# Gathered columns of a graph layer in groups of up to four tiles instead of three, with a ring of four groups instead of five

## What was changed

The groups become wider and the ring holds fewer of them: four groups of up to four columns (16 slots of gathered rows) in place of five of up to three (15 slots). The masked rows have two groups of four slots in place of three groups of three. Nothing else is edited; the order of the groups, their places in the dense loop, the masks' waits and the sizes of the semaphore counts follow from these constants. A layer's 457 columns then make 130 groups (104 of four columns, 4 of three, 7 of two, 15 of one), where they made 166 (141 of three, 9 of two, 16 of one).

```diff
--- before.py
+++ after.py
@@ -105,7 +105,7 @@
 WIDTH = [sum(c > r for c in PLAN) for r in range(ROUNDS)]
 FIRST = [sum(WIDTH[:r]) for r in range(ROUNDS + 1)]
 STATIC = FIRST[ROUNDS]
-GC, RING_G = 3, 5
+GC, RING_G = 4, 4
 BY_ROUND = [(r, t, min(GC, WIDTH[r] - t)) for r in range(ROUNDS) for t in range(0, WIDTH[r], GC)]
 
 SPREAD = [(k + 0.5) / len(part) for part in ([g for g in BY_ROUND if g[2] > 1], [g for g in BY_ROUND if g[2] == 1])
@@ -120,7 +120,7 @@
 FIRST_SPAN = (58, 632)
 SUM_LAG = 6
 PARTS_AT = [0, 1, 3, 5, 7, 9]
-GM_RING = 3
+GM_RING = 2
 
 
 def quad_of(at):
```

## The computation

```python
def _pna_layer(h, src, dst, WM, bM, WU, bU, g_t, b_t, Wmix, bmix, g_o, b_o):
    msg = jnp.concatenate([h[src], h[dst]], axis=1) @ WM + bM
    deg = jax.ops.segment_sum(jnp.ones(src.shape[0], h.dtype), dst, num_segments=n)
    s = jax.ops.segment_sum(msg, dst, num_segments=n)
    mean, mean_sq = s / denom, jax.ops.segment_sum(msg * msg, dst, num_segments=n) / denom
    mx = jax.ops.segment_max(msg, dst, num_segments=n)
    mn = jax.ops.segment_min(msg, dst, num_segments=n)
    agg = jnp.concatenate([mean, mx, mn, std, var, s], axis=1)
    h_neigh = jnp.concatenate([agg, agg * amp, agg * att], axis=1)
    hu = (jnp.concatenate([h, h_neigh], axis=1) @ WU + bU) / sqrt(n)
    hm = leaky_relu(_batchnorm(hu, g_t, b_t) @ Wmix + bmix, 0.01)
    return relu(_batchnorm(hm + h, g_o, b_o)) + h

h = jnp.maximum(_layernorm(x), 0.0)      # x is 6250 x 64 float32
for i in range(4):                       # src and dst hold 206250 edges, sorted by dst
    h = _pna_layer(h, src, dst, WM[i], ...)
return x + h
```

## Where the time went without the edit

| what | value |
| --- | --- |
| time, median of 3 runs | 3728.47 us (3725.94 to 3728.63) |
| the profiled execution's own time; its span | 3731.13 us; 3729.4 us |
| busy: TensorE, VectorE, ScalarE, GpSimd | 81%, 81%, 49%, 61% of the span |
| gathers of left-over columns (line 952), all four layers | 1828, mean 1033 ns, 1887.4 us |
| greatest, least and sum of groups (lines 1533, 1534, 1538) | 664 each; 226.6, 223.7 and 346.1 us |
| masks (line 675) | 1828, mean 390 ns, 598.2 us |
| chain that ended last | issue 20%, GpSimd 13%, VectorE 12%, TensorE 10%, DMA 10%, ScalarE 4% |

### Its profile

The page is one execution under the profiler, slowest core; times in us unless marked ns, Lnnn a source line. Parts: engine busy times, 40 slices in busy tenths (PEclk is TensorE's granted clock), DMA queues, the critical chain, the costliest instruction groups (busy, mean ns, idle before and its releaser), DMA issues.

```text
span 3729.4 us, 84280 instructions
## 1 busy us (share of the span) xinstructions
PE 3035.2 (81%) x26848; PEld 1789.6 (48%) x26848; DVE 3025.6 (81%) x5957; ACT 1823.6 (49%) x4172; POOL 2278.4 (61%) x2221
## 2 busy tenths in 40 slices
PE   0045788888887799999978799999977899999976
PEld 0022444444446655555548455555556455555564
DVE  6599788888878798888878788888877888888875
ACT  3302344444444655555545555555545655555544
POOL 6401677777775077777762377777760577777650
PEclk9997899999999999999989899999999999999997
DMA  7001888878885166666671366656660565566640
GB/s 221 18 0 36 284 273 276 273 257 287 278 287 199 40 189 192 193 184 200 211 258 39 105 190 187 188 186 206 210 229 8 166 188 188 184 198 202 229 150 36
DMA packets 237982, 675.74 MB, mean 181 GB/s; under 512 B 83871, under 2 KB 101003, under 8 KB 234827
## 3 DMA queue, kind: packets, MB, share of 16 engines
q1 hardware_dynamic: 126673, 426.42, 34.6%
q0 software_dynamic: 78400, 192.26, 17.5%
q10 hardware_dynamic: 32618, 54.15, 4.2%
HBM read 523.47 MB, written 153.60 MB: 182 GB/s over the span
## 4 chain that ended last, share of the span: by engine, by line
issue 20%; POOL 13%; DVE 12%; PE 10%; DMA 10%; ACT 4%; DVEq 1%; ACTq 0%; POOLq 0%
POOL rows L952 12%; DMA rows<-table,lists 9%; PE bank L1988 4%; DVE scr L1461 2%; DVE accL L1538 2%; DVE scr L1470 2%; PE bank L1973 1%; PE bank L1902 1%; PE bank L1984 1%; ACT bank L656 1%; ACT scr L828 1%; DVE accL L1534 1%; POOL accL L995 1%; DVEq L411 1%; PE bank L1890 1%
## 5 line engine op out<-in xcount | busy, mean ns | idle before, releaser
L952 POOL DMA_INDIRECT rows<-table,lists x1828 | 1887.4, 1033 | 647.8 <-issue 522.2
L1902 PE MATMUL bank<-RE,split 125*64 125x482 bf16 x15600 | 1721.8, 370 | 41.9 <-ACT scr L632 39.4
L1902 PEld LDWEIGHTS bank<-RE,split 125*64 125x64 bf16 x15600 | 889.6, 111 | 776.2 <-ACT scr L632 49.3
L1890 PE MATMUL bank<-RE,split 127*64 127x482 bf16 x7800 | 916.3, 371 | 193.4 <-DVE scr L1470 167.1
L656 ACT ACTIVATE bank<-bank 128x964 f32<-128x964 f32 x624 | 576.2, 923 | 632.2 <-DVE scr L1461 621.0
L675 ACT ACTIVATE split<-rows,masks 128x128 f32<-128x128 f32 x1828 | 598.2, 390 | 551.1 <-DMA rows<-table,lists 295.6
L1890 PEld LDWEIGHTS bank<-RE,split 127*64 127x64 bf16 x7800 | 427.8, 110 | 601.9 <-DVE scr L1470 241.3
L1461 DVE TENSOR_TENSOR scr<-scr,bank 128x964 f32<-128x964 f32 x624 | 693.9, 1112 | 24.9 <-ACT scr L651 12.2
L1470 DVE TENSOR_TENSOR scr<-scr,bank 128x964 f32<-128x964 f32 x624 | 693.6, 1112 | 6.5 <-ACT bank L656 3.6
L1533 DVE TENSOR_TENSOR accL<-accL,rows 128x192 f32<-128x192 f32 (+2 forms) x664 | 226.6, 341 | 326.4 <-DMA rows<-table,lists 319.7
L1538 DVE TENSOR_TENSOR accL<-accL,split 128x384 f32<-128x384 f32 (+2 forms) x664 | 346.1, 521 | 40.7 <-ACT split L675 39.5
(11 more groups left out here) (291 smaller groups left out, 2666.3 us busy)
## 6 DMA issues: line engine op xcount, KB each, us to landing
RE<-ohd SPq DMA_DIRECT2D x395, 602.5 KB
RE<-by_chunk SPq DMA_DIRECT2D x130, 602.5 KB
ohd<-RE SPq DMA_DIRECT2D x130, 602.5 KB
rows<-table,lists POOLq DMA_INDIRECT x1828
left<-accL POOLq DMA_DIRECT2D x20, 1280.0 KB
dense_d<-scr ACTq DMA_DIRECT2D x104, 241.0 KB
split<-dense_d ACTq DMA_DIRECT2D x16, 625.0 KB, 6.4
table<-accL SPq DMA_DIRECT2D x18, 448.0 KB
```

The costliest lines, as they stand in the source:

```text
L952: nc.gpsimd.indirect_dma_start(ring[:, b * GC + k, :], None, table, bass.IndirectOffsetOnAxis(ap=lists[:, c:c + 1], axis=0)).then_inc(col_ ...
L1890: ins = nc.tensor.matmul(pair_bank(i, k)[half(k), 0:CH], split[0:NP + 2, k, q, 0:D], columns_of(k, NP + 2), start=q == 0, stop=q == 2)
L1902: ins = nc.tensor.matmul(SB[h * D:(h + 1) * D, 0:CH], split[0:NP, k, q, h * D:(h + 1) * D], columns_of(k, NP), start=k == 0 and q == 0, st ...
```

## Measured

Change in run time: +0.53%.

The changed kernel takes 3751.14 us (median of 4, 3740.98 to 3759.84), the kernel before 3728.55 us beside it. The ratio is 1.0053, with a 95% interval of 1.0033 to 1.0074: slower by about 22.6 us, or 0.5%. The profiled execution is the fastest of the four, so the trace shows the lower end of the loss: its span is 3739.1 us against 3729.4.

A forecast was written before the change was run, and what follows sets the result against it. The prediction took GpSimd's gathering to fill the stretch, with its wait for VectorE's freeing sum as the possible gain. From 3728 us it took off 18 for faster VectorE and added 5 for coarser groups: about 3715 us, range 3685 to 3760.

The forecast's parts named there:

- gathering fills the stretch: In layers one and two, GpSimd's gathers with their issue gaps fill the time; layer two has 76.86 of 100 us busy.
- GpSimd's wait for the sum which frees the slots: What can be gained is where GpSimd is held up by VectorE's slot-freeing sum, 79.9 us over four layers.
- the ring's window is about as long as before: In the ring of gathered rows, GpSimd can be 12 gathers ahead before and after, about 15 us.
- a faster VectorE wins back 16 to 20 of the 79.9 us: In GpSimd's waits for the freeing sum, a faster VectorE recovers a fifth to a quarter, 16 to 20 us.
- VectorE saves about 67 us: In the group sums and their like on VectorE, 432 instructions fewer save about 67 us of work.
- most of it is not on the path: Most of VectorE's saving only lengthens its wait for gathered rows, already 293.2 us, and does not move the end.
- coarser groups give back about 5 us: VectorE starts groups 1.2 us later and the ring holds fewer columns around one-column groups, costing about 5 us.
- the strongest way to the other side: Less slack around narrow groups, at chunk and layer ends: GpSimd's wait grows from 79.9 to 120 us, time about 3765 us.
- "Slower": The outcome that the whole kernel gets slower by over 0.2%, given a chance of 0.30.
- the two groups of masked rows: Named with the four-group ring as leaving less slack around narrow groups; together GpSimd's wait becomes 120 us, time about 3765 us.

## Looking back

### Why the prediction was wrong

The prediction forecast 3715 us, 13 us faster; the kernel took 3751.14 us, 22.6 us slower (ratio 1.0053, 1.0033 to 1.0074). The time lay within its range of 3685 to 3760 us, which covered both signs, but it moved the other way.

The main cause is the ring of gathered rows. GpSimd may gather a group only when VectorE has added up the group one ring earlier, which frees its slots. With four groups instead of five in the ring, GpSimd can be only three whole groups ahead. Given the fifth group back, with everything else of the change kept, the kernel took 3706.1 us, 45.0 us less than the changed kernel and 0.7% faster than the kernel before. In the trace the loss sits where a narrow group takes a whole group's place; no run took the narrow groups away, so this part is read and not tested.

- That gathering fills the stretch, and that GpSimd's wait for the sum which frees the slots is what can be won or lost: right. Over three rings with groups of three, with four, five and six groups, this wait was 272.5, 79.9 and 51.3 us, and the time 3871.33, 3728.55 and 3714.94 us.
- That the ring's window is about as long as before, "12 gathers" either way: this is the step that failed. It counted full groups only. A layer also has 15 groups of one column, 7 of two and 4 of three, spread among the 104 of four. With them the columns that may be gathered ahead of a group and not yet be summed fall from 11.1 to 10.7 on average and from 9 to 7 at the least. In layer one, GpSimd's waits of over 0.4 us at the start of a group were 7.1 us in sum before and 40.7 us after, and 39.4 of these came with a narrow group among the three ahead, though only 57 of the 126 groups that can wait in this way stand so. The gathering of layer one took 21.8 us more (686.5 for 664.7).
- That a faster VectorE wins back 16 to 20 of the 79.9 us that GpSimd waited for the sum: this term failed too. About 0.3 us stand before every one of the 1828 gathers, whatever releases it (the counts that the prediction used show it: 1660 gathers after "issue", 165 after the sum and 3 after a store of the table). Without the waits of at most 0.4 us, the 79.9 us are 34.8 us, in 17 waits. The faster VectorE did not shorten them: in layers two to four they went from 26.5 us to 32.5 us. The 1 to 2 us by which the gathering of each of these layers got shorter is in the records of the gathers themselves, 6.7 us in all.
- That VectorE saves about 67 us: the records of the group instructions did get 67.9 us shorter, 728.5 instead of 796.4, but such records overlap with their neighbours', and VectorE's busy time fell by only 33.7 us, from 3025.6 to 2991.9. That most of it is not on the path was right: VectorE's wait for gathered rows rose by 36.4 us.
- That coarser groups give back about 5 us: far too small. The prediction did name the fewer columns around the groups of one column in this term, but did not count them.
- What was named as the strongest way to the other side, less slack around narrow groups, is what the trace shows, at 97.9 us of wait and 3751 us instead of the 120 and 3765 given for it. "Slower" had a chance of 0.30. The other half of that sentence, the two groups of masked rows, was not the cause: with three of them the changed kernel took 3747.92 us (ratio 1.0043, 1.0028 to 1.0058), and for the kernel before with two of them no change was found (1.0001, 0.9986 to 1.0017), though ScalarE then waited 130.8 us for the sum and not 8.2.

Why it is layer one that pays is read from the trace and was not tested. Three things differ there. VectorE also makes the 0/1 matrices, 117 comparisons of 919 ns in that stretch before the change, and they stand between a group's landing and its freeing sum: in the 4.6 us before the sum that ended one wait of 4.19 us after the change, two of them began on VectorE. A gather also took more there, 1125 ns against 1004 in layer two before the change. And the rows came later: where VectorE stood waiting for them in the changed kernel, the median from the end of a group's last gather record to the group's first use was 5.1 us in layer one (46 groups), and 2.7, 2.9 and 2.9 us in the other layers. Which of the three decides stays open. Nor does the trace, which is of the fastest of the four executions, show where the rest of the 22.6 us lies; 9.7 us of it are in the spans, and 5.9 us were hidden by an earlier start of the gathers.

### What to carry to other kernels

Count a ring in the units that the slow engine delivers, over the real list of groups with its narrow ones, and look at the least value, not at slots times groups: here 15 slots in five groups did better than 16 in four. Widening the groups was worth something here when the number of groups in the ring stayed (3706.1 us with five groups of four, 20 slots), since then the look-ahead grows and the instructions fall. About half of that gain came with look-ahead alone: six groups of three, 18 slots, have the ratio 0.9964 to the kernel before, the five groups of four 0.9930.

Where a fixed gap stands before every instruction, count only the waits beyond it before putting a price on them: of 79.9 us, 34.8 us were left. And take an engine's saving from its busy time, not from the sum of its records (33.7 us against 67.9).

A large wait of another engine on the same sum (130.8 us of ScalarE's) says nothing until one sees who waits for that engine.

### What was not expected of the hardware

The loss grew steeply as the look-ahead got short. From 13.9 to 11.1 columns ahead (six and five groups of three) the kernel lost about 13 us, and from 11.1 to 8.3 (four groups of three) 144 us. Part of what a ring has to cover is the time that the rows are under way after the record of a gather has ended; how much of the steep loss comes from it was not tested. Layer two of the kernel after, timeline:

```profile
1614.87 1.14 POOL L952 DMA_INDIRECT rows<-table,lists  x1 [0.30 <-issue]
...
1618.61 0.43 DVE L1533 TENSOR_TENSOR accL<-accL,rows 128x256 f32<-128x256 f32 x1 [0.94 <-DMA rows<-table,lists]
```

This gather is the last of its group. Its record ends at 1616.01, but VectorE can use the group only at 1618.61, 2.6 us later. The Trainium skill, "Perfetto Trace Analysis", section "DMA Instruction — SWDGE (GPSIMD)", says that such a record ends when the last of the processors has generated its descriptors, and not when the data has moved. The trace agrees: here the group's use came 2.6 us after that end. In layer one, where more DMA runs beside the gathers (a share of 0.78 in the window of 700 to 900 us, 0.60 in that of 1550 to 1650 us), the median over the groups that VectorE waited for was 5.1 us. A ring has to cover this time besides the gathers' own.
